# Second group's norms scaled by two engines, and the next attention weights rounded piece by piece

## What was changed

ScalarE scales chunk 0 of group 1's transposed norms, after its last gelu of group 0 and before it rounds the last hidden piece; VectorE scales chunk 1 alone. ScalarE's rounding of the norms now waits for both chunks. The three attention weights of the next layer, which ScalarE rounded in one run ahead of the norms, are rounded one by one ahead of the gelus of pieces 0, 1 and 2. GpSimd splits the first of them (before: the third), and VectorE splits the second and third after the splits of pieces 1 and 2 (before: the first and second, after pieces 0 and 1).

```diff
--- before.py
+++ after.py
@@ -617,7 +617,7 @@
                 group_rstd(l, 1)
                 pool.wait_ge(hn_ready, q_before(l, T - 1) + 1)
                 if l + 1 < LAYERS:
-                    split_attn(l + 1, (2,))
+                    split_attn(l + 1, (0,))
                     add_b2(l, 1)
                 else:
                     add_b2(l, 1)
@@ -805,11 +805,18 @@
                 if t == 4:
                     round_w2(l, part)
 
+            def scale_hnT(l, g, chunks=range(DC)):
+
+                for c in chunks:
+                    act.wait_ge(hnT_ps, (l * NG + g) * DC + (DC if g == 0 else c + 1))
+                    act.activation(hnT_bank(g, c), hnT_bank(g, c), ACT.Identity, bias=col("ln", l * 2 * DC + DC + c),
+                                   scale=col("ln", l * 2 * DC + c)).then_inc(hnT_ready, 1)
+
             def round_hnT_hi(l, g):
 
                 act.wait_ge(expanded, (l * NG + g) * 2 * NM)
                 for c in range(DC):
-                    act.wait_ge(hnT_ready, (l * NG + g) * DC + (DC if g == 0 else c + 1))
+                    act.wait_ge(hnT_ready, (l * NG + g + 1) * DC)
                     act.activation(hnTh[:, c, 0:group_width(g)], hnT_bank(g, c), ACT.Copy).then_inc(hnT_hi, 1)
 
             def round_hid(l, g, m):
@@ -865,12 +872,14 @@
                 round_hid(l, 0, 0)
                 for m in range(1, NM):
                     gelu(l, 0, m)
+                    if m == NM - 1:
+                        scale_hnT(l, 1, (0,))
                     round_hid(l, 0, m)
 
-                if l + 1 < LAYERS:
-                    round_attn(l + 1)
                 round_hnT_hi(l, 1)
                 for m in range(NM):
+                    if l + 1 < LAYERS and m < 3:
+                        round_attn(l + 1, m, m + 1)
                     gelu(l, 1, m)
                     round_hid(l, 1, m)
                     if l + 1 < LAYERS:
@@ -1628,8 +1637,8 @@
                                           ps[2 * a + i][:, :].rearrange("p (h b q) -> p h b q", h=2, b=2))
                 ins.then_inc((pTA_ready, pTB_ready)[a], 1)
 
-            def scale_hnT(l, g):
-                for c in range(DC):
+            def scale_hnT(l, g, chunks=range(DC)):
+                for c in chunks:
                     dve.wait_ge(hnT_ps, (l * NG + g) * DC + (DC if g == 0 else c + 1))
                     dve.tensor_scalar(hnT_bank(g, c), hnT_bank(g, c), col("ln", l * 2 * DC + c), col("ln", l * 2 * DC + DC + c),
                                       ALU.mult, ALU.add).then_inc(hnT_ready, 1)
@@ -1740,7 +1749,7 @@
                 gate(l, 0, 4)
                 split_hid(l, 0, 4)
                 gate(l, 0, 5)
-                scale_hnT(l, 1)
+                scale_hnT(l, 1, (1,))
                 split_hid(l, 0, 5)
                 split_hnT(l, 1)
                 if last:
@@ -1755,7 +1764,7 @@
                         for t in GROUPS[1]:
                             gate_state(l, t)
                     if not last:
-                        if m < 2:
+                        if m in (1, 2):
                             split_attn(l + 1, m)
                         if m == 2:
                             split_hT(l + 1, 1)
```

## The computation

```python
def _layer(x, wqkv, qs, ksc, wo, lg, lb, w1, b1, w2, b2):
    ...                                  # local attention, window 128
    x = x + o @ wo
    h = shift_token(x)
    mu = h.mean(-1, keepdims=True)
    var = h.var(-1, keepdims=True)
    h = (h - mu) / jnp.sqrt(var + 1e-05) * lg + lb
    h = h @ w1 + b1
    a, g = jnp.split(h, 2, axis=-1)
    h = a * jax.nn.gelu(g, approximate=False)
    x = x + h @ w2 + b2
    return x
for l in range(2):                       # width 256, hidden 682
    x = _layer(x, wqkv[l], ...)
```

## Where the time went without the edit

| what | value |
|---|---|
| time, median of 3 runs (range) | 290.68 us (289.08 to 290.87) |
| time of the profiled execution | 290.22 us |
| its span, slowest core (core 5) | 288.3 us |
| spans of the eight cores | 286.0 to 288.3 us |
| busy share, TensorE / VectorE / ScalarE / GpSimd | 89% / 75% / 57% / 45% |
| gates of group 1, first layer, start | 157.35, 160.14, 162.93, 164.91, 167.50, 169.51 us |
| table load after them; the next layer's first square | 170.68; 171.97 us |
| granted TensorE clock, 153 to 157 us, cores 0 to 7 | 0.50, 0.50, 0.57, 0.60, 0.50, 0.57, 1.00, 0.50 |

### Profiler output for the unedited kernel

The page is one execution under the profiler, slowest core; times in us unless marked ns, Lnnn a source line. Parts: engine busy times, 40 slices in busy tenths (PEclk is TensorE's granted clock), DMA queues, the critical chain, the costliest instruction groups (busy, mean ns, idle before and its releaser), DMA issues.

```text
span 288.3 us, 5625 instructions; the slowest of 8 cores (286.0 to 288.3 us)
## 1 busy us (share of the span) xinstructions
PE 256.9 (89%) x1936; PEld 221.5 (77%) x1936; DVE 215.0 (75%) x618; ACT 164.5 (57%) x395; POOL 129.9 (45%) x134
## 2 busy tenths in 40 slices
PE   1877899779899999979987998989999997998996
PEld 0655789557588888878977997868888887898985
DVE  1268877978869797996773847597979899669552
ACT  1225862155679696948453472486969685743430
POOL 1023296435847685794015007185858578012000
PEclk9999999979899999999995999999999999999999
DMA  5889970000000000060010000350000000000101
GB/s 121 178 259 316 314 195 24 0 0 2 3 0 2 9 2 9 9 212 22 15 60 0 1 2 0 95 197 1 11 1 11 0 11 1 11 3 0 36 0 57
DMA packets 9499, 15.82 MB, mean 55 GB/s; under 512 B 1442, under 2 KB 7219, under 8 KB 9472
## 3 DMA queue, kind: packets, MB, share of 16 engines
q1 hardware_dynamic: 9328, 15.34, 18.6%
q0 software_dynamic: 144, 0.13, 0.4%
HBM read 14.42 MB, written 0.66 MB: 52 GB/s over the span
## 4 chain that ended last, share of the span: by engine, by line
PE 39%; DVE 23%; issue 13%; POOL 11%; ACT 6%; DMA 3%; SPq 2%; DVEq 0%; ACTq 0%; POOLq 0%
PE ps L1173 9%; POOL rn L535 5%; PE ps L1028 4%; PE ps L1103 4%; DMA xq<-x_seq 3%; PE ps L1121 3%; PE ps L1048 3%; DVE ps L1649 3%; PE ps L1074 3%; POOL w_lo L564 2%; PE ps L1193 2%; PE ps L1086 2%; PE ps L957 2%; PE ps L981 2%; ACT hidh L820 2%
## 5 line engine op out<-in xcount | busy, mean ns | idle before, releaser
L535 POOL TENSOR_TENSOR rn<-ssum,minus_half 128x8 f32<-128x8 f32 x21 | 34.4, 1639 | 53.5 <-DVE ssum L1482 53.1
L740 ACT ACTIVATE probs<-probs,minus_max 128x256 f32<-128x256 f32 x80 | 39.8, 499 | 10.7 <-DVE minus_max L1544 10.6
L1028 PE MATMUL ps<-attn_hi_sb,xT 128*128 128x512 f32 x128 | 45.4, 410 | 0.5 <-DVE xT L1463 0.5
L1544 DVE CUSTOM_DVE_ANT_0 probs<-ps,mask_sb,rn 128x256 f32<-128x256 f32 x80 | 33.9, 480 | 6.0 <-PE ps L1074 6.0
L1173 PE MATMUL ps<-hnTh,w_hi 128*114 128x256 f32 (+3 forms) x96 | 31.7, 330 | 2.7 <-DVE hnTl L1641 1.9
L1173 PE MATMUL ps<-hnTl,w_hi 128*114 128x256 f32 (+3 forms) x96 | 30.6, 319 | 0.0
L1173 PE MATMUL ps<-hnTh,w_lo 128*114 128x256 f32 (+3 forms) x96 | 30.5, 318 | 0.0
L1028 PEld LDWEIGHTS ps<-attn_hi_sb,xT 128*128 128x128 f32 x128 | 24.5, 191 | 6.9 <-issue 0.5
L820 ACT ACTIVATE hidh<-ps 114x256 fp32r<-114x256 f32 (+3 forms) x24 | 10.5, 438 | 27.9 <-DVE ps L1649 27.9
L1028 PE MATMUL ps<-attn_lo_sb,xT 128*128 128x512 f32 x64 | 25.5, 398 | 0.0
L1103 PE MATMUL ps<-pT,values 128*64 128x128 f32 x320 | 22.7, 286 | 1.5 <-ACT pT L748 1.5
(11 more groups left out here) (173 smaller groups left out, 684.9 us busy)
## 6 DMA issues: line engine op xcount, KB each, us to landing
attn_w<-wqkv SPq DMA_DIRECT2D x2, 1536.0 KB, 11.3
w_flat<-w SPq DMA_DIRECT2D x2, 1364.0 KB
tab<-tables SPq DMA_DIRECT2D x2, 768.0 KB, 11.9
w_in<-w SPq DMA_DIRECT2D x2, 570.0 KB
xq<-x_seq SPq DMA_DIRECT2D x8, 128.0 KB, 5.7
attn_w<-wo SPq DMA_DIRECT2D x2, 512.0 KB, 8.7
rows<-rows SPq DMA_DIRECT2D x1, 769.0 KB, 10.1
state<-x_own SPq DMA_DIRECT2D x1, 768.0 KB, 15.7
```

Source lines behind the costliest of these rows:

```text
L535: pool.tensor_tensor(rn[:, t % 2, c], ssum[:, n % 2, c], minus_half[:, 0:H], ALU.pow).then_inc(inverted, 1)
L740: act.activation(probs[:, a, i, :], probs[:, a, i, :], ACT.Exp, scale=-1.0, bias=minus_max[:, t % 2, h:h + 1], accum_out=lsum[:, t % 2, h: ...
L1028: mm = pe.matmul(bank[:, :], xT[:, a, c, at:at + P], wqkv_s[b][:, c, i * INNER:(i + 1) * INNER], start=(c == n == 0), stop=(c == DC - 1 an ...
L1544: dve.tensor_tensor_reduce(out=probs[:, a, i, :], in0=score_of(a, i), in1=mask, scale=rn[:, t % 2, H + h:H + h + 1], scalar=-MASKED, op0=A ...
```

## On the chip

The edit saved 1.2% of the run time.

| | before | after |
|---|---|---|
| time, median of 6 runs each | 290.34 us | 287.03 us |
| ratio after / before, 95% interval | | 0.9877 (0.9848 to 0.9906) |
| time of the profiled execution | 290.22 us | 286.84 us |
| span, slowest core (core 5 in both) | 288.3 us | 284.9 us |
| spans of the eight cores | 286.0 to 288.3 us | 281.6 to 284.9 us |

The kernel is faster by 1.2%. The last two lines are differences of the starts of two VectorE instructions on the same core, so they leave out what happens before the stretch; the work between the two stretches takes 92.6 to 92.8 us in both kernels. On core 5 the two stretches together are 3.37 us shorter, and its span is 3.4 us shorter, so nothing else gained or lost.

What follows compares the result with a forecast made beforehand. The second group's expansion was taken to wait for a serial chain through ScalarE and VectorE. 290.7 less 2.1 (first layer) less 0.6 (second layer) gave 288.0 us; likeliest 287.9, range 286.3 to 290.4.

Steps and rivals of the forecast that it cites:

- the run of roundings bounded the start of group 1: First layer: ScalarE rounds three attention weights (2.94 us) before the scaled norms, so the second group's expansion waits.
- expansion would start 2.6 us sooner: First layer, TensorE: norms rounded from about 149.65, split from 150.2, expansion near 150.8 in place of 153.43.
- the clock would hold once the idle stretch was gone: First layer, TensorE: without idling, twelve matmuls take about 2.2 us, not 3.9; first gate near 153.1, 4.2 us sooner.
- scaling a chunk on ScalarE is nearly free: First layer: ScalarE idles 0.56 us before the rounding at 149.09, about one activation's 0.58; VectorE saves about 0.6 us.
- 2.1 us of the early start would be given back between the gates: First layer, group one: roundings (about 1 us) ahead of gelus and later VectorE splits (1.22) lengthen steps by 2.1 us.
- the second layer gains 0.6 us: Second layer: no weights to round, full clock; only the shorter scaling counts, about 0.6 us of the 1.26.
- The chances: Whole kernel: faster by over 1% 0.43, within 1% 0.51, slower by over 1% 0.06.
- The way to the other side: Group one: TensorE idles near 1 us in three pieces, clock falls; time about 291.5 us; no separate chance given.
- The price put on it: Next layer's projections start at half speed after the clock falls in group one, returning 3 us or more.

## Review

### Why the prediction was right, and which terms were mis-sized

The main cause: the three roundings of the next layer's attention weights no longer stand in one run of 2.94 us on ScalarE ahead of the rounding of the second group's norms. TensorE waits for those norms, so it starts the second group sooner; and without the long wait its granted clock no longer falls. With this half of the change alone the kernel took 287.32 us, ratio 0.990 (0.9858 to 0.9942), and the first layer's stretch from the last gate of group 0 to the last gate of group 1 took 18.3 us, against 20.9 to 21.3 before on seven cores. With the shared scaling alone it took 290.3 us, ratio 0.9993 (0.9974 to 1.0011), and the stretch was no shorter.

How the first layer's gain divides, on core 5, the slowest of the kernel before and after:

| kernel | stretch, us |
|---|---|
| before | 20.95 |
| before, clock held at 1.00 by matmuls added in TensorE's idle time | 19.48 |
| roundings spread over the pieces, scaling not shared | 18.32 |
| the whole change | 17.96 |

So 1.47 us are the clock, 1.16 the shorter chain of the spread roundings and 0.36 the shared scaling, 2.99 us in all. The cores whose clock had stayed down longer (stretch 21.3) gained 3.4, and the one core whose clock had not fallen (19.45) gained 1.5.

Point by point:

- That the run of roundings bounded the start of group 1, and that expansion would start 2.6 us sooner, near 150.8. Right: 150.97 against 153.43, or 2.46 us.
- That the clock would hold once the idle stretch was gone, the twelve matmuls up to the first gate take 2.2 us, and that gate come near 153.1, 4.2 us sooner. The mechanism was right, and the clock was a term of the sum in its own right: it was 1.00 on all cores from 149 to 161 us, and the twelve matmuls took 2.45 us in place of 3.92. The gate came at 153.42, 3.93 us sooner, 0.3 less than forecast. In the kernel before, matmuls added in TensorE's idle time, whose result is overwritten, changed nothing but TensorE's activity, and all eight cores kept 1.00 where seven had lost it. The Trainium skill's page "TensorE: Matmul & The Clock Gate", section "What's actually happening", says that "the default state is throttled, and activity releases the throttle". The added matmuls agree with it.
- That scaling a chunk on ScalarE is nearly free. Right: it took 0.65 us where 0.58 was expected, and the rounding behind it started at 149.09 in both kernels. No table load was added by it: core 5 has five in both.
- That 2.1 us of the early start would be given back between the gates, with steps of 2.85, 3.0, 3.45, 2.85 and 2.1. This term was mis-sized: the steps were 2.61, 2.79, 3.12, 2.60 and 1.99, and 0.95 us were given back. The mechanism was right: VectorE waited for the second gelu, which stood behind a rounding, and its weight splits fell into the second and third step. The prediction does not say how it got its steps; the durations and waits along each step's chain in the trace after, added up, give 2.81, 2.97, 3.38, 2.80 and 2.15, close to the forecast, so the likely error is that durations of instructions that stand back to back on one engine were added. In the trace they overlap by about 0.1 us: a rounding of 1.05 us began at 154.47 and the gelu behind it at 155.42; a split of 1.22 us began at 157.69 and the gate behind it at 158.82. Two or three such joints stand in each step. The Trainium skill's page "ScalarE: Activation LUTs", section "What ACT_TABLE_LOAD costs", says that back-to-back activations overlap by about 93 ns. The trace's 0.10 us agrees.
- The kernel before could have shown this. In its last two steps nothing was moved, and they took 2.59 and 2.01 us, where 2.85 and 2.1 were forecast: 0.35 of the 1.15 us of error. The first of these two is also a pattern for the new first step, as a rounding of 1.05 us, of the output weight, stands ahead of its gelu; the new first step took 2.61. Timeline of core 5, before:

```profile
164.91 0.62 DVE L1649 SCALAR_TENSOR_TENSOR ps<-ps,cols,gel 114x384 f32<-114x384 f32 x1
165.95 1.05 ACT L667 ACTIVATE attn_hi_sb<-attn_w 128x1024 fp32r<-128x1024 f32 x1
166.90 0.57 ACT L826 ACTIVATE gel<-ps,cols 114x384 f32<-114x384 f32 x1
167.50 0.63 DVE L1649 SCALAR_TENSOR_TENSOR ps<-ps,cols,gel 114x384 f32<-114x384 f32 x1 [0.86 <-ACT gel L826]
```

- That the second layer gains 0.6 us. This term was mis-sized too: it gained 0.4. Sharing the scaling let the last contraction start 0.6 us sooner, but the first norms were not ready sooner (their rounding starts 1.17 us behind the last gate with the scaling shared or not). The expansion, which had followed the contraction at once, now waited for the split of these norms and came 2.40 us behind the last gate in place of 2.86, the gates 0.4 sooner.
- The errors partly cancel: 1.15 us less were given back, but the first gate gained 0.3 less and the second layer 0.2 less. So 2.7 us were forecast and 3.4 came on core 5, whose span went from 288.3 to 284.9. The time was 287.03 us where 287.9 was named. The chances leaned to a change within 1%; the measured ratio, 0.9877, is just past it, by the term for what is given back.
- The way to the other side, that longer steps in group 1 would leave TensorE idle near 1 us in each of three pieces and let the clock fall there, did not happen. On core 5 TensorE waited twice in these pieces, 0.44 and 0.55 us, and the clock stayed at 1.00 on all cores to 169 us. The price put on it, 3 us or more, came from no row; behind the longer waits of the kernel before the fallen clock cost 1.5 to 1.9 us.

### What to carry to other kernels

Look for work of a later stage that stands in one run on an engine ahead of an instruction that the busiest engine waits for, and put it, piece by piece, behind that instruction, where it holds the busiest engine up less; here the pieces gave back 0.95 us of the 3.93 that the early start won. When TensorE's idle time is shortened, price the matmuls behind it at the clock that they then get: here it was as large a term as the wait itself, and cores of one run differed in it by 1.5 to 1.9 us. When you sum a chain of instructions on one engine, take the spacing of their starts from the trace, not the sum of their durations, and look first for a step of the same make-up that the kernel already has.

### What the runs showed of the hardware that was not expected

- The same idle time does not cost the same clock on every core. In the kernel before, core 6 idled 1.84 us and kept 1.00, and core 5 idled 1.85 and had 0.57 in the next 4 us; with the shared scaling alone the stretch was 20.9 to 21.0 us on five cores and 21.7 to 21.8 on three, with one program.
- With the roundings spread and the scaling not shared, a single idle time of 0.95 us ahead of the last contraction, with none behind it, left the clock at 1.00 on all eight cores. With the scaling shared and the roundings in one run, 0.37 us ahead of it and 2.43 us behind it were followed by a fallen clock on all eight.
- A float32 matmul of 128 by 128 identity by identity is two in the trace, 0.117 us apart at full clock. Fifteen of them, added to fill 1.85 us of idle time, took 3.3 us and delayed the expansion behind them by 1.6 us; seven took less than the idle time and delayed nothing.
